# Two attention value groups of a graph put into one run of the next turn, in a two-block graph kernel on Trainium2

## Chip, cores and metric

The kernel runs on one core of one Trainium2 chip. The metric is the device time of one execution in microseconds (us).

## What is computed

32 graphs of 256 nodes with 384 features go through two blocks. The first block has two graph layers with a masked exponential attention, the second has 12 attention heads of 32 features. Both end in a layer norm. Cut to what matters:

```python
def L0(h, adj, W_left, W_right, W_lin, b_lin, ln_a, ln_b):      # two layers
    for l in range(2):
        m_left, m_right = h @ W_left[l].T, h @ W_right[l].T
        u = where_upper(adj, h @ m_left.T, h @ m_right.T) / sqrt(384)
        e = exp(u) * adj
        ctx = (e / (e.sum(2) + 1e-10)) @ (h @ W_lin[l].T + b_lin[l])
        h = relu(layer_norm(ctx, ln_a[l], ln_b[l]))
    return h

def L1(x, adj, Wq, bq, Wk, bk, Wv, bv, beta):                   # 12 heads of 32
    scores = q @ k.T / sqrt(32) + beta * adj, where adj > 0 else -9e15
    return softmax(scores) @ v                                   # heads side by side

x = layernorm(x + L0(x, adj, ...))
x = layernorm(x + L1(x, adj, ...))
```

## The kernel before

Everything of a graph lies in SBUF. The work is a pipeline by hand over the five engines: each engine has its own program (`@block.tensor`, `@block.scalar`, `@block.vector`, `@block.gpsimd`, `@block.sync`), whose order is the order in which the calls stand in its `body` (VectorE: `steps`, with the parts `opening` and `rest`). Engines meet only at semaphores, one for each kind of step; `count(name, g, k)` is the value that stands for the k-th such step of graph g.

A turn t of `body` works on graph t in the second block (`gat`) and on graph n = t + 1 in the first (`gnn`), and on what is left over of graph t - 1 (`older`). Turns 1 to 29 and one more run in a hardware loop; turns -1, 0, 30 and 31 are written out (`bodies`, L249). In the last turn there is no next graph, so TensorE has no projections to fill its time.

The steps that the change and the prediction speak of, as they stand on TensorE:

- `project(0, f)` (L407): products of the next graph, in three matmuls for each exact one (L343 to L345). The first of a turn, `project(0, 0)`, waits for `xt_lo`, the split input that GpSimd makes in `split_x` (L1151).
- `head_scores(h)` (L504, matmuls L511), `head_transpose(h, g)` (L372, matmuls L377): the scores of a head, and the four transposes of its exponentials. The transposes wait for `p_done`, which ScalarE's `heads` gives (exponentials, L696). Scores and transposes share three banks of PSUM in a ring, so that each also waits for the reader of the bank's last use.
- ScalarE (`copy_transposed`, L614) or VectorE copies a transposed head into one of `PT_SLOTS` = 5 slots of `probs_t`; a copy waits until the value group that read the slot before is done.
- `head_values(chunk, g)` (L381, matmuls L393): the value product of four heads (a value group; there are three, chunks 0 to 2), each head in its own 32 columns of the array, into one half of the bank `PV_BANK`. Each of its 8 matmuls runs as two records in the profile.
- ScalarE's `copy_values` (L620) copies the result to `pvt`, `transpose_values` (L398, matmuls L402) turns it into the other half of that bank, VectorE's `read_values` (L791: a reciprocal L794, a product L801) scales it and GpSimd's `add_x1` (L1196) adds x1. One bank and one `pvt` serve all three groups, so each group goes through this chain before the next one starts.
- `transpose_x1(k)` (L472, matmuls L479): transposes of x1, the input of the second block, which VectorE makes in `normalise_x1` (L980) at the end of a chain that starts with `shift_rows` (L949) and `add_x`.

In a turn, group 0 lies between the heads 4 and 5, group 1 behind the scores of head 11, group 2 behind `transpose_x1` of the next turn. The edge between two turns on TensorE therefore reads: scores of head 11, group 1, transposes of head 9, [branch of the loop], `project(0, 0)`, transposes of group 1's result, transposes of heads 10 and 11, `project(0, 1)`.

```python
                for k in range(SC):
                    for quarter in range(HPC):
                        h = chunk * HPC + quarter
                        last = nc.tensor.matmul(psum[quarter * HD:quarter * HD + HD, PV_BANK, 0:S],
```

Of the kernel before, what the change touches and what calls it, by code (L numbers as in the profile page):

```python
# [29 lines left out]
ACT = mybir.ActivationFunctionType  # L30

B, S, D = 32, 256, 384
# [72 lines left out]

PT_SLOTS = 5


STAGING = 4


# [13 lines left out]
def two_block_kernel(nc, x, xt, adj, adjt, w_gnn, b_lin, ln_a, ln_b, ln_cols, w_qkv, bqk_cols, bv, beta, out):  # L125
    ctx = ExitStack()
    with ctx:
# [212 lines left out]
        def _(pe):  # L340
# [40 lines left out]
            def head_values(chunk, g):  # L381


                for h in range(chunk * HPC, chunk * HPC + HPC):
                    name, k = pt_copied(h)
                    if h % HPC == HPC - 1 or name != pt_copied(h + 1)[0]:
                        pe.wait_ge(sig[name], count(name, g, k))
                pe.wait_ge(sig["v_ready"], count("v_ready", g, SC))
                pe.wait_ge(sig["pv_read"], count("pv_read", g, chunk))
                for k in range(SC):  # L390
                    for quarter in range(HPC):
                        h = chunk * HPC + quarter
                        last = nc.tensor.matmul(psum[quarter * HD:quarter * HD + HD, PV_BANK, 0:S],  # L393
                                                v[:, k, h * HD:h * HD + HD],
                                                probs_t[:, h % PT_SLOTS, k, :], start=k == 0, stop=k == SC - 1)
                last.then_inc(sig["pvt_filled"], 1)

            def transpose_values(chunk, g):  # L398

                pe.wait_ge(sig["pvt_copied"], count("pvt_copied", g, chunk + 1))  # L400
                for i in range(SC):
                    last = nc.tensor.transpose(psum[:, PV_BANK, S + i * P:S + (i + 1) * P],  # L402
                                               pvt[:, i * P:(i + 1) * P], ident[:])
                last.then_inc(sig["pv_filled"], 1)

            def body(t, n, gat, gnn, more, older):
# [197 lines left out]
        def _(act):  # L604
# [9 lines left out]
            def copy_transposed(h, g):  # L614
                act.wait_ge(sig["pt_filled"], count("pt_filled", g, h + 1))
                act.wait_ge(sig["pvt_filled"], count("pvt_filled", g, (h - PT_SLOTS) // HPC + 1))
                nc.scalar.activation(probs_t[:, h % PT_SLOTS, :, :].rearrange("p k s -> p (k s)"),  # L617
                                     ring("pt", h), ACT.Copy).then_inc(sig["pt_act"], 1)

            def copy_values(chunk, g):  # L620
                act.wait_ge(sig["pvt_filled"], count("pvt_filled", g, chunk + 1))
                act.wait_ge(sig["pv_filled"], count("pv_filled", g, chunk))
                nc.scalar.activation(pvt[:], psum[:, PV_BANK, 0:S], ACT.Copy).then_inc(sig["pvt_copied"], 1)

            def body(t, n, gat, gnn, more, older):
# [75 lines left out]
                if older:  # L701
                    copy_transposed(HEADS - 2, t - 1)
                if older:
                    copy_transposed(HEADS - 1, t - 1)

# [59 lines left out]
                copy_head(8)  # L765
                heads(10)
                heads(11)
                if gat:
                    copy_values(1, t)
                copy_head(9)  # L770

# [9 lines left out]
        def _(dve):  # L781
# [8 lines left out]

            def read_values(chunk, g):  # L791

                dve.wait_ge(sig["p_done"], count("p_done", g, HPC * chunk + HPC))
                nc.vector.reciprocal(recip[:, chunk], psums[:, :, chunk * HPC:chunk * HPC + HPC, :])\  # L794
                    .then_inc(sig["recip_ready"], 1)
                dve.wait_ge(sig["recip_ready"], count("recip_ready", g, chunk + 1))
                dve.wait_ge(sig["pv_filled"], count("pv_filled", g, chunk + 1))
                if chunk == 0:
                    dve.wait_ge(sig["out_stored"], count("out_stored", g, 0))
                dst = last_values[:] if chunk == DC - 1 else o[:, :, chunk * P:(chunk + 1) * P]  # L800
                nc.vector.tensor_tensor(dst.rearrange("p i (g d) -> p i g d", d=HD),  # L801
                                        psum[:, PV_BANK, S:2 * S].rearrange("p (i g d) -> p i g d", i=SC, d=HD),
                                        recip[:, chunk].broadcast_to([P, SC, HPC, HD]), ALU.mult)\
                    .then_inc(sig["pv_read"], 1)
# [19 lines left out]
            def steps(t, n, gat, gnn, more, older):  # L824
# [155 lines left out]
                def normalise_x1():  # L980
                    if not gat:
                        return
                    dve.wait_ge(sig["root_ready"], count("root_ready", t, LAYERS + 1))
                    dve.wait_ge(sig["x1t_filled"], count("x1t_filled", t, 0))
                    dve.wait_ge(sig["z_ready"], count("z_ready", t, -1))
# [44 lines left out]
                def heads(*steps):  # L1030
                    if not gat:
                        return
                    for k in steps:
                        head_max(k)
                        h = k - T_LAG
                        if h in PT_ON_VECTOR:
                            dve.wait_ge(sig["pt_filled"], count("pt_filled", t, h + 1))
                            dve.wait_ge(sig["pvt_filled"], count("pvt_filled", t, (h - PT_SLOTS) // HPC + 1))
# [21 lines left out]
                def rest():  # L1060
                    own[0] = 0
                    first_weight(3)
                    query_key(0)
                    if older:
                        read_values(2, t - 1)
                    if not gat:
# [38 lines left out]
                    heads(10)  # L1105
                    if gat:
                        read_values(0, t)
                    if not gat:
# [29 lines left out]
            rest()  # L1138
            read_values(1, B - 1)
            read_values(2, B - 1)  # L1140
            out_stats(B - 1)
# [3 lines left out]
        def _(pool):  # L1145
# [50 lines left out]
            def add_x1(g, chunk):  # L1196
# [3 lines left out]
                added = x1[:, :, cols]  # L1200
                if chunk == DC - 1:
                    added = last_values[:]
# [19 lines left out]
            def body(t, n, gat, gnn, more, older):  # L1222
# [19 lines left out]

                if older:
# [64 lines left out]
```

## Time and profile before

| | |
|---|---|
| time, median of 3 runs | 1780.63 us (1779.7 to 1780.7) |
| profiled execution | 1781.28 us, its span 1779.1 us |
| mean granted clock of TensorE | 0.988 |
| busy: TensorE matmuls | 1737.8 us (98%) |
| busy: VectorE | 1391.2 us (78%) |
| busy: ScalarE | 1008.8 us (57%) |
| busy: GpSimd | 581.1 us (33%) |
| DMA queues | hardware_dynamic (132096 packets), and two for instructions (14 and 13 packets) |

The span goes from the first to the last instruction, the execution's own time also has what lies around it. A busy share says only how long an engine had something in work; records of matmuls overlap, so the distance between the starts of two records tells what a matmul costs. A timeline row gives the start, the time from the first start to the last end, and in square brackets the idle time before it with what ended that.

### The profile page before, as it was taken

How to read it: one execution, taken by the hardware profiler on the slowest of the kernel's cores; microseconds unless marked ns; L12 is line 12 of the kernel's file. 1: busy time of each engine (PE TensorE's matmuls, PEld its weight loads, DVE VectorE, ACT ScalarE, POOL GpSimd, SP SyncE). 2: the span in 40 equal slices, each digit the busy share in tenths (PEclk: the TensorE clock that was granted, in tenths of full speed). 3: DMA queues.
4: the chain of work that ended last, by engine and by line, in shares of the span. 5: the costliest groups of instructions: out<-in, count | busy, mean ns of one | idle time of the engine just before them, and what ended most of it. 6: DMA issues, size and time to landing. Idle time of an engine off the chain costs nothing.

```text
span 1779.1 us, 45800 instructions
## 1 busy us (share of the span) xinstructions
PE 1737.8 (98%) x13338; PEld 1642.5 (92%) x13338; DVE 1391.2 (78%) x4365; ACT 1008.8 (57%) x2860; POOL 581.1 (33%) x902
## 2 busy tenths in 40 slices
PE   8999999999999999999999999999999999999975
PEld 7999999999999999999999999999999999999964
DVE  4778778878778878778878778878778878778873
ACT  3366655566655566655566655566655566655554
POOL 2223324333324333324333324333324333324312
PEclk8999999999999999999999999999999999999987
DMA  5123232223232223232223332223232223232212
GB/s 180 41 67 91 77 86 62 71 71 91 77 86 61 72 71 91 77 86 60 71 72 91 77 86 60 71 72 91 77 86 59 72 72 91 77 85 60 72 46 71
DMA packets 132123, 136.74 MB, mean 77 GB/s; under 512 B 21632, under 2 KB 119680, under 8 KB 132096
## 3 DMA queue, kind: packets, MB, share of 16 engines
q1 hardware_dynamic: 132096, 136.41, 28.5%
q8 instruction: 14, 0.23, 0.1%
q14 instruction: 13, 0.11, 0.0%
HBM read 48.24 MB, written 12.58 MB: 34 GB/s over the span
## 4 chain that ended last, share of the span: by engine, by line
PE 95%; DVE 2%; SPq 1%; issue 1%; POOL 1%; ACT 0%; DMA 0%; POOLq 0%; DVEq 0%; ACTq 0%
PE psum L343 24%; PE psum L345 23%; PE psum L344 23%; PE psum L377 10%; PE psum L393 5%; PE psum L511 5%; PE psum L479 1%; PE psum L468 1%; PE psum L402 1%; SPq L280 1%; PE psum L364 0%; POOL act_lo_sb L1161 0%; DMA out<-o_sb 0%; DVE w_lo_sb L822 0%; ACT w_hi_sb L611 0%
## 5 line engine op out<-in xcount | busy, mean ns | idle before, releaser
L696 ACT ACTIVATE probs_sb<-scores_sb,neg_max_sb 128x256 f32<-128x256 f32 x768 | 381.8, 500 | 117.0 <-DVE neg_max_sb L1025 117.0
L1025 DVE CUSTOM_DVE_ANT_0 scores_sb<-psum,amask_sb 128x256 f32<-128x256 f32 x768 | 291.2, 419 | 121.6 <-PE psum L511 103.5
L343 PE MATMUL psum<-act_hi_sb,w_hi_sb 128*128 128x256 f32 x1152 | 337.7, 293 | 6.5 <-issue 4.2
L345 PE MATMUL psum<-act_hi_sb,w_lo_sb 128*128 128x256 f32 x1152 | 327.1, 284 | 0.0
L344 PE MATMUL psum<-act_lo_sb,w_hi_sb 128*128 128x256 f32 x1152 | 326.9, 284 | 0.0
L377 PE MATMUL psum<-ident_sb,probs_sb 128*128 128x128 f32 x1536 | 233.3, 278 | 4.1 <-ACT probs_sb L696 2.3
L343 PEld LDWEIGHTS psum<-act_hi_sb,w_hi_sb 128*128 128x128 f32 x1152 | 221.4, 192 | 7.7 <-issue 6.2
L344 PEld LDWEIGHTS psum<-act_lo_sb,w_hi_sb 128*128 128x128 f32 x1152 | 221.7, 192 | 0.0
L345 PEld LDWEIGHTS psum<-act_hi_sb,w_lo_sb 128*128 128x128 f32 x1152 | 221.3, 192 | 0.0
L617 ACT ACTIVATE probs_t_sb<-psum 128x512 f32<-128x512 f32 x320 | 186.1, 592 | 48.9 <-PE psum L377 48.9
L377 PEld LDWEIGHTS psum<-ident_sb,probs_sb 128*128 128x128 f32 x1536 | 179.4, 141 | 33.3 <-issue 14.5
L685 ACT ACTIVATE qk_sb<-psum,bqk_col_sb 128x256 fp32r<-128x256 f32 x192 | 80.8, 472 | 196.4 <-PE psum L345 196.4
L1005 DVE SCALAR_TENSOR_TENSOR qk_sb<-psum,bqk_col_sb,qk_sb 128x256 fp32r<-128x256 f32 x192 | 84.1, 479 | 113.9 <-ACT qk_sb L685 106.6
L636 ACT ACTIVATE n_hi_sb<-psum 128x512 fp32r<-128x512 f32 x192 | 113.7, 592 | 97.9 <-PE psum L345 96.1
L343 PE MATMUL psum<-x1t_hi_sb,w_hi_sb 128*128 128x256 f32 x576 | 166.7, 289 | 0.7 <-DVE x1t_lo_sb L996 0.7
L345 PE MATMUL psum<-x1t_hi_sb,w_lo_sb 128*128 128x256 f32 x576 | 163.3, 283 | 0.0
L344 PE MATMUL psum<-x1t_lo_sb,w_hi_sb 128*128 128x256 f32 x576 | 163.2, 283 | 0.0
L1159 POOL CAST act_hi_sb<-xt_raw_sb 128x256 fp32r<-128x256 f32 x96 | 38.3, 399 | 381.7 <-DVE e_lo_sb L884 379.2
L511 PE MATMUL psum<-qk_stack_sb 96*128 96x256 f32 x768 | 158.9, 302 | 1.8 <-ACT probs_t_sb L617 1.5
L696 ACT ACTIVATION_READ_ACCUMULATOR probs_sb<-scores_sb,neg_max_sb 128x1 f32 x768 | 144.8, 189 | 0.0
L852 DVE TENSOR_TENSOR n_lo_sb<-psum,n_hi_sb 128x512 fp32r<-128x512 f32 x192 | 128.8, 684 | 14.4 <-ACT n_hi_sb L636 11.3
L511 PEld LDWEIGHTS psum<-qk_stack_sb 96*128 96x128 f32 x768 | 119.0, 191 | 16.4 <-issue 14.8
(111 smaller groups left out, 4479.4 us busy)
## 6 DMA issues: line engine op xcount, KB each, us to landing
qk_stack_sb<-qk_sb SPq DMA_DIRECT2D x1152, 64.0 KB, 2.0
xt_raw_sb<-xt SPq DMA_DIRECT2D x32, 384.0 KB, 3.4
x_rows_sb<-x SPq DMA_DIRECT2D x32, 384.0 KB, 3.0
out<-o_sb SPq DMA_DIRECT2D x32, 384.0 KB, 2.7
adj_rows_sb<-adj SPq DMA_DIRECT2D x32, 256.0 KB, 2.6
adjt_rows_sb<-adjt SPq DMA_DIRECT2D x32, 256.0 KB, 2.6
scores_sb<-w_gnn SPq DMA_DIRECT2D x2, 576.0 KB, 6.8
probs_sb<-w_gnn SPq DMA_DIRECT2D x2, 576.0 KB, 8.2
```

What stands on the lines that cost most here:

```text
L343: nc.tensor.matmul(dst, a_hi, b_hi, start=first, stop=False)
L344: nc.tensor.matmul(dst, a_hi, b_lo, start=False, stop=False)
L345: return nc.tensor.matmul(dst, a_lo, b_hi, start=False, stop=last)
L377: last = nc.tensor.transpose(ring("pt", h)[:, k * S + i * P:k * S + (i + 1) * P], probs[:, h % 3, i, k * P:(k + 1) * P], ident[:])
L393: last = nc.tensor.matmul(psum[quarter * HD:quarter * HD + HD, PV_BANK, 0:S], v[:, k, h * HD:h * HD + HD], probs_t[:, h % PT_SLOTS, k, :], ...
L511: last = nc.tensor.matmul(ring("qk", h)[:, i * S:(i + 1) * S], qk_stack[0:3 * HD, chunk % 2, slot, 0, i * P:(i + 1) * P], qk_stack[0:3 * H ...
L617: nc.scalar.activation(probs_t[:, h % PT_SLOTS, :, :].rearrange("p k s -> p (k s)"), ring("pt", h), ACT.Copy).then_inc(sig["pt_act"], 1)
L636: nc.scalar.activation(n_hi[:, f, :], bank, ACT.Copy).then_inc(sig["proj_hi"], 1)
L696: last = nc.scalar.activation(probs[:, k % 3, i, :], scores[:, k % 3, i, :], ACT.Exp, bias=neg_max[:, k, i:i + 1], scale=-1.0, accum_out=p ...
L852: nc.vector.tensor_tensor(lo, bank, hi.bitcast(F32), ALU.subtract).then_inc(sig["proj_lo"], 1)
L1005: last = nc.vector.scalar_tensor_tensor(qk[:, c, 3 * i, :], shared("qk", c)[:, i * S:(i + 1) * S], bqk_col[:, i * DC + c:i * DC + c + 1], ...
L1025: last = nc.vector.tensor_tensor_reduce(out=scores[:, h % 3, i, :], in0=ring("qk", h)[:, i * S:(i + 1) * S], in1=amask[:, i, :], scale=-1. ...
```

## The change

Group 1 moves from the end of its turn to the next turn, directly in front of group 2. The two results lie in the two halves of `PV_BANK` (`values_at`) and in two `pvt` buffers, and are transposed into the half that they came from. `with_bank` makes the readers of group 1 wait for group 2 as well, since both write the same bank. Head 9 is transposed with heads 10 and 11. With eight slots for transposed heads only heads 8 to 11 take over a slot, from group 0 (`slot_freed`). VectorE takes both reciprocals and both reads in front of its part of the query and key, and GpSimd keeps two thirds of x1 (`keep_x1`) where it kept one. In the last turn the old places stay, but for head 9, which is transposed in front of group 1. The space that is set apart for dynamic DMA is set to 4096.

```diff
-PT_SLOTS = 5
+PT_SLOTS = 8
+def slot_freed(h):
+    return 1 if h >= PT_SLOTS else 0
...
-        pvt = sb("pvt", [P, S])
+        pvt = sb("pvt", [P, 2, S])
-        last_values = sb("last_values", [P, SC, P])
+        new_values = sb("new_values", [P, SC, 2 * P])
...
+        def values_at(chunk):
+            return psum[:, PV_BANK, chunk // 2 * S:(chunk // 2 + 1) * S]
+        def with_bank(chunk, g):
+            alone = chunk == 0 or isinstance(g, int) and g == B - 1
+            return chunk + 1 if alone else DC
...
             def transpose_values(chunk, g):
-                pe.wait_ge(sig["pvt_copied"], count("pvt_copied", g, chunk + 1))
+                pe.wait_ge(sig["pvt_copied"], count("pvt_copied", g, with_bank(chunk, g)))
...
                 project(0, 0)
                 if older:
-                    transpose_values(1, t - 1)
-                    head_transpose(HEADS - 2, t - 1)
-                if older:
-                    head_transpose(HEADS - 1, t - 1)
+                    for h in range(HEADS - 3, HEADS):
+                        head_transpose(h, t - 1)
                 project(0, 1)
...
                 if older:
+                    head_values(1, t - 1)
                     head_values(2, t - 1)
                 query_key(0)
                 if older:
+                    transpose_values(1, t - 1)
                     transpose_values(2, t - 1)
...
                 head_scores(11)
-                if gat:
+                if not gnn:
+                    transpose_head(9)
                     head_values(1, t)
-                transpose_head(9)
...
                 if older:
+                    copy_values(1, t - 1)
                     copy_values(2, t - 1)
...
                 def opening():
-                    if older:
-                        read_values(1, t - 1)
                     shift_rows()
...
                     first_weight(3)
+                    if older:
+                        for chunk in (1, 2):
+                            sums_inverted(chunk, t - 1)
+                        for chunk in (1, 2):
+                            read_values(chunk, t - 1)
                     query_key(0)
-                    if older:
-                        read_values(2, t - 1)
...
             def keep_x1(g):
-                cols = slice((DC - 1) * P, D)
+                cols = slice(P, D)
...
-                if older:
-                    add_x1(t - 1, 1)
                 if gat:
                     inverse_root(mv, root, t, "var_ready", LAYERS + 1, "var_shifted", "root_ready")
                 mask_exponentials()
                 if older:
+                    add_x1(t - 1, 1)
                     add_x1(t - 1, 2)
...
-    nc = bacc.Bacc("TRN2", target_bir_lowering=False, num_devices=1)
+    nc = bacc.Bacc("TRN2", target_bir_lowering=False, num_devices=1, dynamic_dma_scratch_size=4096)
```

The first place is TensorE at the end of the loop's body, before (line numbers are those of each kernel; `qk_stack_sb` are the scores of head 11, `v_sb` a value group, `ident_sb,probs_sb` the transposes of head 9):

```order
L370 REGISTER_ALU [waits stacked11]
L511 MATMUL psum<-qk_stack_sb 128x256 [waits pt_act]
L511 MATMUL psum<-qk_stack_sb 128x256
L393 MATMUL psum<-probs_t_sb,v_sb 32x256 [waits pv_read,v_ready,pt_act]
L393 MATMUL psum<-probs_t_sb,v_sb 32x256 x7
L370 REGISTER_ALU [waits p_done]
L377 MATMUL psum<-ident_sb,probs_sb 128x128 [waits max_done]
L377 MATMUL psum<-ident_sb,probs_sb 128x128 x3
L253 REGISTER_ALU
L253 COMPARE_AND_BRANCH
```

The same place of TensorE in the change:

```order
L384 REGISTER_ALU [waits stacked11]
L526 MATMUL psum<-qk_stack_sb 128x256 [waits pt_act]
L526 MATMUL psum<-qk_stack_sb 128x256
L267 REGISTER_ALU
L267 COMPARE_AND_BRANCH
```

The value group and the transposes of head 9 have left the end of the body; behind the scores of head 11 comes the loop's branch at once.

The second place is TensorE between the transposes of x1 (`x_sb`) and the first query and key (`x1t`), before:

```order
L479 MATMUL psum<-ident_sb,x_sb 128x128 [waits proj_lo]
L479 MATMUL psum<-ident_sb,x_sb 128x128
L387 REGISTER_ALU
L388 ISA [waits pt_act]
L393 MATMUL psum<-probs_t_sb,v_sb 32x256 [waits pv_read,v_ready]
L393 MATMUL psum<-probs_t_sb,v_sb 32x256 x7
L236 REGISTER_ALU
```

The same place of TensorE in the change:

```order
L494 MATMUL psum<-ident_sb,x_sb 128x128 [waits proj_lo]
L494 MATMUL psum<-ident_sb,x_sb 128x128
L401 REGISTER_ALU
L402 ISA [waits pt_act]
L404 ISA [waits v_ready]
L408 MATMUL psum<-probs_t_sb,v_sb 32x256 [waits pv_read]
L408 MATMUL psum<-probs_t_sb,v_sb 32x256 x7
L401 REGISTER_ALU
L408 MATMUL psum<-probs_t_sb,v_sb 32x256 [waits pv_read,v_ready,pt_act]
L408 MATMUL psum<-probs_t_sb,v_sb 32x256 x7
L241 REGISTER_ALU
```

Group 1 now stands in front of group 2, with no other matmul between them.

The third place is VectorE's opening in the loop (`ln_a`: end of the layer before, `recip` and `o_sb`: group 1, `ln_b`: `shift_rows`, `x_rows`: `add_x`), before:

```order
L945 SCALAR_TENSOR_TENSOR c_sb<-c_sb,mv_sb,ln_a_bc_sb 128x384
L789 REGISTER_ALU
L794 RECIPROCAL recip_sb<-psums_sb 128x8 [waits p_done,vec_step]
L796 REGISTER_ALU
L801 TENSOR_TENSOR o_sb<-psum,recip_sb 128x2x128 [waits pv_filled,recip_ready]
L954 SCALAR_TENSOR_TENSOR c_sb<-c_sb,scale_sb,ln_b_bc_sb 128x384 x2
L964 SCALAR_TENSOR_TENSOR c_sb<-c_sb,x_rows_sb 128x768 [waits x_loaded,rows_shifted]
```

The same place of VectorE in the change:

```order
L966 SCALAR_TENSOR_TENSOR c_sb<-c_sb,mv_sb,ln_a_bc_sb 128x384
L805 REGISTER_ALU
L975 SCALAR_TENSOR_TENSOR c_sb<-c_sb,scale_sb,ln_b_bc_sb 128x384 [waits vec_step]
L975 SCALAR_TENSOR_TENSOR c_sb<-c_sb,scale_sb,ln_b_bc_sb 128x384
L985 SCALAR_TENSOR_TENSOR c_sb<-c_sb,x_rows_sb 128x768 [waits x_loaded,rows_shifted]
```

The reciprocal and the read of group 1 are gone from here, and with them the wait for its transposes.

## Rows read from the trace of the kernel before

**Rows 1.** The page: the chain that ended last, by engine.
```profile
PE 95%; DVE 2%; SPq 1%; issue 1%; POOL 1%; ACT 0%; DMA 0%; POOLq 0%; DVEq 0%; ACTq 0%
```

**Rows 2.** Timeline of TensorE at one edge: start, us, engine, line.
```profile
855.97 0.48 PE L511 MATMUL psum<-qk_stack_sb 96*128 96x256 f32 x2
856.29 0.34 PE L343 MATMUL psum<-lin_hi_sb,e_hi_sb 128*128 128x386 f32 x1
...
857.35 0.60 PE L377 MATMUL psum<-ident_sb,probs_sb 128*128 128x128 f32 x4
857.71 0.48 PE L511 MATMUL psum<-qk_stack_sb 96*128 96x256 f32 x2
858.23 1.07 PE L393 MATMUL psum<-probs_t_sb,v_sb 128*32 128x256 f32 x16
859.23 0.66 PE L377 MATMUL psum<-ident_sb,probs_sb 128*128 128x128 f32 x4
...
861.88 0.38 PE L402 MATMUL psum<-ident_sb,pvt_sb 128*128 128x128 f32 x2
862.10 1.04 PE L377 MATMUL psum<-ident_sb,probs_sb 128*128 128x128 f32 x8
862.89 0.37 PE L343 MATMUL psum<-act_hi_sb,w_hi_sb 128*128 128x256 f32 x1
```

**Rows 3.** Timeline of TensorE: two passes of a value group; 36 matmuls' first, next.
```profile
874.74 0.40 PE L393 MATMUL psum<-probs_t_sb,v_sb 128*32 128x256 f32 x4
...
874.74 0.61 PE L393 MATMUL psum<-probs_t_sb,v_sb 128*32 128x256 f32 x8
...
879.87 0.28 PE L343 MATMUL psum<-x1t_hi_sb,w_hi_sb 128*128 128x256 f32 x1
...
884.18 0.34 PE L343 MATMUL psum<-w_hi_sb,x1t_hi_sb 128*128 128x384 f32 x1
```

**Rows 4.** Timelines: end of head 11's exponentials on ScalarE; a wait of TensorE for head 0's.
```profile
860.89 0.18 ACT L696 ACTIVATION_READ_ACCUMULATOR probs_sb<-scores_sb,neg_max_sb 128x1 f32 x1
...
890.76 0.19 ACT L696 ACTIVATION_READ_ACCUMULATOR probs_sb<-scores_sb,neg_max_sb 128x1 f32 x1
...
890.73 0.28 PE L345 MATMUL psum<-act_hi_sb,w_lo_sb 128*128 128x256 f32 x1
891.00 0.65 PE L377 MATMUL psum<-ident_sb,probs_sb 128*128 128x128 f32 x4
```

**Rows 5.** Timelines of VectorE and TensorE from the edge to the transposes of x1.
```profile
864.10 0.20 DVE L794 RECIPROCAL recip_sb<-psums_sb 128x8 f32<-128x8 f32 x1
...
864.68 1.14 DVE L954 SCALAR_TENSOR_TENSOR c_sb<-c_sb,scale_sb,ln_b_bc_sb 128x384 f32<-128x384 f32 x2
...
870.80 0.56 DVE L864 TENSOR_TENSOR u_sb<-psum,umask_sb 128x384 f32<-128x384 f32 x1 [0.27 <-PE psum L345]
...
871.63 0.87 DVE L988 TENSOR_SCALAR x_sb<-c_sb,mv_sb,root_sb 128x384 f32<-128x384 f32 x2
872.70 0.56 DVE L852 TENSOR_TENSOR lin_lo_sb<-psum,lin_hi_sb 128x384 fp32r<-128x384 f32 x1 [0.20 <-ACT lin_hi_sb L638]
...
873.54 0.82 PE L479 MATMUL psum<-ident_sb,x_sb 128*128 128x128 f32 x6
874.28 1.07 PE L393 MATMUL psum<-probs_t_sb,v_sb 128*32 128x256 f32 x16
```

**Rows 6.** Timeline of GpSimd: last split of x; the root behind the copy of x1.
```profile
857.74 0.73 POOL L1161 TENSOR_TENSOR act_lo_sb<-xt_raw_sb,act_hi_sb 128x256 fp32r<-128x256 f32 x1
...
861.57 0.83 POOL L1227 TENSOR_TENSOR root_sb<-mv_sb,half_sb 128x2 f32<-128x2 f32 x1 [2.07 <-DVE mv_sb L907]
```

**Rows 7.** Timeline of TensorE in the last turn: transposes of x1, value group 2.
```profile
1725.44 1.54 PE L479 MATMUL psum<-ident_sb,x_sb 128*128 128x128 f32 x6 [8.45 <-DVE x_sb L988]
1726.92 1.94 PE L393 MATMUL psum<-probs_t_sb,v_sb 128*32 128x256 f32 x16
```

**Rows 8.** The loop's branch on TensorE's sequencer: ns min/median/max, first and last start.
```profile
L253 PEldq COMPARE_BRANCH  x1: 208/208/208, 858.5 to 858.5; - x1
```

More of the change, by code:

```diff
@@ L388, in head_values @@
                 pe.wait_ge(sig["v_ready"], count("v_ready", g, SC))
-                pe.wait_ge(sig["pv_read"], count("pv_read", g, chunk))
+                read = 1 if chunk == 2 and with_bank(1, g) == DC else chunk
+                pe.wait_ge(sig["pv_read"], count("pv_read", g, read))
                 for k in range(SC):
@@ L392, in head_values @@
                         h = chunk * HPC + quarter
-                        last = nc.tensor.matmul(psum[quarter * HD:quarter * HD + HD, PV_BANK, 0:S],
+                        last = nc.tensor.matmul(values_at(chunk)[quarter * HD:quarter * HD + HD, :],
                                                 v[:, k, h * HD:h * HD + HD],
@@ L398, in transpose_values @@
             def transpose_values(chunk, g):
-                pe.wait_ge(sig["pvt_copied"], count("pvt_copied", g, chunk + 1))
+                pe.wait_ge(sig["pvt_copied"], count("pvt_copied", g, with_bank(chunk, g)))
                 for i in range(SC):
-                    last = nc.tensor.transpose(psum[:, PV_BANK, S + i * P:S + (i + 1) * P],
-                                               pvt[:, i * P:(i + 1) * P], ident[:])
+                    last = nc.tensor.transpose(values_at(chunk)[:, i * P:(i + 1) * P],
+                                               pvt[:, chunk % 2, i * P:(i + 1) * P], ident[:])
                 last.then_inc(sig["pv_filled"], 1)
@@ L620, in copy_values @@
             def copy_values(chunk, g):
-                act.wait_ge(sig["pvt_filled"], count("pvt_filled", g, chunk + 1))
-                act.wait_ge(sig["pv_filled"], count("pv_filled", g, chunk))
-                nc.scalar.activation(pvt[:], psum[:, PV_BANK, 0:S], ACT.Copy).then_inc(sig["pvt_copied"], 1)
+                act.wait_ge(sig["pvt_filled"], count("pvt_filled", g, with_bank(chunk, g)))
+                act.wait_ge(sig["pv_filled"], count("pv_filled", g, max(chunk - 1, 0)))
+                nc.scalar.activation(pvt[:, chunk % 2, :], values_at(chunk), ACT.Copy).then_inc(sig["pvt_copied"], 1)
             def body(t, n, gat, gnn, more, older):
@@ L701, in body @@
                 if older:
-                    copy_transposed(HEADS - 2, t - 1)
-                if older:
-                    copy_transposed(HEADS - 1, t - 1)
+                    for h in range(HEADS - 3, HEADS):
+                        copy_transposed(h, t - 1)
                 def copy_head(h):
@@ L766, in body @@
                 heads(10)
+                if not gnn:
+                    copy_head(9)
                 heads(11)
-                if gat:
+                if not gnn:
                     copy_values(1, t)
-                copy_head(9)
             for m in range(3):
@@ L789, in own_step, with sums_inverted @@
                 dve.wait_ge(vec_step, graph * VEC_STEPS + own[0])
-            def read_values(chunk, g):
+            def sums_inverted(chunk, g):
                 dve.wait_ge(sig["p_done"], count("p_done", g, HPC * chunk + HPC))
@@ L795, in read_values @@
                     .then_inc(sig["recip_ready"], 1)
+            def read_values(chunk, g):
                 dve.wait_ge(sig["recip_ready"], count("recip_ready", g, chunk + 1))
-                dve.wait_ge(sig["pv_filled"], count("pv_filled", g, chunk + 1))
+                dve.wait_ge(sig["pv_filled"], count("pv_filled", g, with_bank(chunk, g)))
                 if chunk == 0:
                     dve.wait_ge(sig["out_stored"], count("out_stored", g, 0))
-                dst = last_values[:] if chunk == DC - 1 else o[:, :, chunk * P:(chunk + 1) * P]
+                if chunk == 1:
+                    dve.wait_ge(sig["z_ready"], count("z_ready", g, 0))
+                dst = new_values[:, :, (chunk - 1) * P:chunk * P] if chunk else o[:, :, 0:P]
                 nc.vector.tensor_tensor(dst.rearrange("p i (g d) -> p i g d", d=HD),
-                                        psum[:, PV_BANK, S:2 * S].rearrange("p (i g d) -> p i g d", i=SC, d=HD),
+                                        values_at(chunk).rearrange("p (i g d) -> p i g d", i=SC, d=HD),
                                         recip[:, chunk].broadcast_to([P, SC, HPC, HD]), ALU.mult)\
@@ L984, in normalise_x1 @@
                     dve.wait_ge(sig["x1t_filled"], count("x1t_filled", t, 0))
[L985 removed]
+                    dve.wait_ge(sig["z_ready"], count("z_ready", t, 1 - DC))
                     dve.wait_ge(sig["x1_kept"], count("x1_kept", t, 0))
@@ L1106, in rest @@
                     if gat:
+                        sums_inverted(0, t)
                         read_values(0, t)
@@ L1138, in _ @@
             rest()
-            read_values(1, B - 1)
-            read_values(2, B - 1)
+            for chunk in (1, 2):
+                sums_inverted(chunk, B - 1)
+                read_values(chunk, B - 1)
             out_stats(B - 1)
@@ L1200, in add_x1 @@
                 added = x1[:, :, cols]
-                if chunk == DC - 1:
-                    added = last_values[:]
+                if chunk > 0:
+                    added = new_values[:, :, (chunk - 1) * P:chunk * P]
                     pool.wait_ge(sig["x1_kept"], count("x1_kept", g, 1))
```

5 lines of the change are left out of this document (2 added, 3 removed).

## The prediction

> **What bounds the kernel now.** I read four views: the chain of waits for the engine that bounds, TensorE's timeline for one turn of the loop, the timelines of VectorE, ScalarE and GpSimd in the same turn, and last the final turn, which has no second graph beside it. TensorE is 95% of the chain that ended last [rows 1]. Inside the loop its matmuls follow each other with hardly a gap. So a turn costs what TensorE's stream costs, and the change is worth what it takes out of that stream, unless something else becomes late in its place. I use short names: S11 for the scores of head 11 (L511), T9 to T11 for the transposes of heads 9 to 11 (L377), V0 to V2 for the value groups (L393), VT1 and VT2 for the transposes of their results (L402), P00 and P01 for the first two projections, X for the transposes of x1 (L479).
>
> **The edge between two turns, before.** From S11 at 857.71 to P01 at 862.89 it is 5.18 us: S11 takes 0.52 until V1 starts, V1 1.00, T9 and P00 together 2.65, VT1 0.22, T10 and T11 0.79 [rows 2]. Where matmuls follow the scores directly, the two score matmuls take 0.32 (855.97 to 856.29), not 0.52 [rows 2].
>
> What V1 itself needs is less than its 1.00. A value group is 16 records in 4 passes of 4 that run side by side on 32 columns each. Two passes end at 875.14 and 875.35 (874.74 + 0.40 and + 0.61), so one pass is 0.21 to 0.22, and four are 0.86 [rows 3]. Going into V1 costs 0.20 (0.52 - 0.32), coming out 0.14 (1.00 - 0.86), and the run of transposes behind it lasts 0.66 where an undisturbed one lasts 0.60 [rows 2]. That is 0.40 us for one visit to the 32-column form, and it is what a second group in the same run does not pay.
>
> **The edge after.** S11 to P00 is then 0.32. P00 is 18 matmuls at 0.12 (36 of them take 4.31 us [rows 3]), 2.16. T9 to T11 are 12 transposes; ten of them take 0.22 + 0.79 = 1.01 now, and two more 0.22, so 1.23 [rows 2]. The sum is 3.71, against 5.18: -1.47 us.
>
> **What moves to the place behind X.** V1 in front of V2 adds four passes, +0.86, and VT1 beside VT2 adds two transposes, +0.22. Together +1.08. The turn's net is -1.47 + 1.08 = **-0.39 us**.
>
> **A wait that this opens: T11.** T11 needs the exponentials of head 11, which ScalarE ends at 861.07 (860.89 + 0.18) [rows 4]. Before, T11 came at 862.5 [rows 2], so nobody waited. In the new order T11 is due at 857.71 + 0.32 + 2.16 + 8 x 0.11 = 861.07, and its weights should be loading a matmul earlier. The trace shows such a wait at T0: ScalarE ends at 890.95 (890.76 + 0.19), the transposes were due at 890.85 and start at 891.00, 0.05 after ScalarE, and their run lasts 0.65 and not 0.60 [rows 4]. For T11 this gives a start at 861.12 instead of 861.07 and 0.05 to 0.07 of refilling: +0.12. Behind T11 on TensorE stands P01, and everything moves with it. The bounds are 0 (ScalarE is 0.1 earlier) and 0.25 (0.1 later). With it a turn saves **0.27 us**.
>
> **Is VectorE in time?** TensorE reaches X 1.47 - 0.12 = 1.35 us earlier, counted from S11, and V1 is no longer in front of X to fill time. Before, x1 was ready at 872.50 and X began at 873.54; the third pair of X also needs the low part of P04, which was ready at 873.26, for a pair due at 873.98: 0.7 to spare, of which the weight load takes 0.1 [rows 5]. VectorE must therefore come 0.75 earlier. The change takes the reciprocal and the read of V1 out of its opening: 864.68 - 864.10 = 0.58 [rows 5]. The rest comes from two waits that now end sooner because they hang on TensorE and on what follows it: 0.27 for the first bilinear product and 0.20 for ScalarE's high part of P04 [rows 5]. Together 0.58 + 0.27 + part of 0.20 is 0.85 to 1.05, so I cost X at nothing, with 0.1 to 0.3 us to spare. This is the thinnest cover of the whole argument. What is late next, if it fails, is X.
>
> **The smaller edits.** P00 now starts at 858.03, and its third part, 0.72 later at 858.75, needs the last split of x, which GpSimd ends at 858.47: 0.2 to spare [rows 6]. ScalarE copies V1 and V2 one after the other while TensorE works through the first query and key, 18 matmuls or 2.16, and VectorE now reads both in front of its own query and key. What hides this is the context product and 4.31 us of query and key behind it [rows 3]: only the third of these needs the bank that VectorE then frees. Without that cover the cost would be VectorE's 0.58 once a turn. The doubled copy of x1 on GpSimd adds less than the 0.73 that an operation with two inputs takes there, in front of a wait of 2.07 [rows 6]; the add of V1 moves behind GpSimd's mask work of the same turn, in front of a root that waits for VectorE. Without that wait it would cost up to 0.73. Eight slots take waits away from the copies; the trace shows none there, so 0. The smaller scratch for dynamic DMA: the page lists no queue that would use it, so 0. No DMA is moved.
>
> **How often.** The edge between turns is passed 31 times (graphs 0 to 30), 30 of them beside a next graph. 30 x 0.27 = 8.1 us.
>
> **The last edge and the tail.** In the last turn TensorE stands idle 8.45 us in front of X, and V2 behind it lasts 1.94 where 1.07 is usual [rows 2, 7]. V1, which used to lie in that idle time, now follows X: four passes at up to twice 0.215, +1.7 at most. Against it the read of V1 leaves VectorE's chain (-0.58), and in the tail T9 no longer stands between V1 and VT1 (-0.4 or more). I take 0, with -1 and +1 as bounds.
>
> **Sum.** The profiled execution took 1781.28 us, of which 1779.1 is the span; that is 0.65 above the median of the three runs, 1780.63. 1781.28 - 8.1 is 1773.2, and on the median 1780.63 - 8.1 = **1772.5 us**. A measurement of this kernel can tell about 0.2%, 3.6 us, from no change.
>
> **Rivals.**
> *T11 does not wait.* If ScalarE is 0.1 us earlier in the new order, a turn saves 0.39, 30 turns 11.8: 1768.8 us. For it: half of the wait is the difference of two nearly equal times. Against it: nothing in front of head 11's exponentials is taken away, as VectorE's read of V0 and its context row still stand before them. Chance 0.16.
>
> *X waits for VectorE; this is the slower side.* Its place is X, its price what VectorE does not gain. If the opening moved by nothing, X would come 0.75 late and a turn would cost 0.75 - 0.27 = +0.48: 1795 us. The point from which it decides is a gain of 0.48 on VectorE: below that the kernel is slower, above 0.75 this rival vanishes. For it: the thin cover, and that V1 was work which TensorE could do while x1 was being made. Against it: the 0.58 alone is above 0.48, and it is certain as two instructions are gone. Chance 0.18: 0.12 for a partial loss (1774 to 1781), 0.06 for slower.
>
> *The loop's branch comes out from cover.* TensorE's branch stood behind V1 and T9; it now stands behind S11 alone. In the trace it begins at 858.5 and takes 0.21 [rows 8], and P00 begins on time 1.1 us later, so the whole way round takes between 0.3 and 1.1 us. S11's second matmul begins at 857.91; if the branch is taken only then, P00, due at 858.03, is up to 1.0 late: between 1769 and 1799 us, and a middle of 0.5 gives 0.5 - 0.39 = +0.11, 1784 us. Against it: TensorE's sequencer ran ahead of the matmuls wherever no semaphore held it, and S11's own waits end early. Chance 0.08, 0.05 of it slower.
> The Trainium skill ("Runtime: NRT & Kernel Launch", section "Instruction fetch mechanics") says that a taken branch whose target is outside the two pages at hand must fetch it by DMA first. By that rule, with the shortest landing on the profile's page, 2.0 us, P00 would be 2.1 late and the time 1832 us; the trace speaks against it, since the same branch stands in this turn too, and P00 is there 1.1 us after it began.
>
> **How the numbers follow.** The forecast (T11 waits 0.05 to 0.2, X does not) has 0.58 and covers 1770 to 1775 us. Faster by over 0.2% (below 1777.1): 0.58 + 0.16 + 0.05 of the partial loss = 0.79. Within 0.2%: 0.07 of the partial loss and 0.03 of the branch, 0.10. Slower: 0.06 + 0.05 = 0.11. The range reaches from the case without a wait and a good tail, 1767.8, to most of the partial loss, 1778.5. It leaves out the slower cases and a little below.
>
> **What would show it.** Right: turns 53.1 to 53.2 us apart where they were 53.4; S11 to P00 0.32; V1 and V2 as one run of 32 records with 1.86 to the next matmul; T11's run with a wait on ScalarE's exponentials of about 0.1. Wrong: a wait of X or of V1 on VectorE's x1 or its low parts in every turn, a gap between S11 and P00, or a turn still 53.4 us long.

## The result, and the profile after

The changed kernel takes 1775.53 us (median of 9 runs, 1772.55 to 1778.29), the kernel before, on the same chip, 1779.70 (9 runs). The ratio over all these runs is 0.9973, with a 95% interval of [0.9964, 0.9982]: faster by 4.8 us, with 3.2 and 6.4 as the interval's ends (the two medians are 4.2 apart). Forecast were 1772.5 us and a gain of 8.1; the range of 1767.8 to 1778.5 holds the result. The sign was right, and the question for the experiments is where some 40% of the gain stayed.

The page of the changed kernel, its span, busy time and chain by engine:

```profile
span 1773.3 us, 45859 instructions
PE 1732.5 (98%) x13338; PEld 1639.5 (92%) x13338; DVE 1394.4 (79%) x4365; ACT 997.4 (56%) x2860; POOL 575.2 (32%) x902
PE 93%; DVE 2%; SPq 1%; issue 1%; ACT 1%; POOL 1%; DMA 0%; POOLq 0%; DVEq 0%; ACTq 0%
```

The span is 5.8 us shorter than before (1779.1), and TensorE still makes up nearly the whole chain (93% where [rows 1] have 95%). So the change has to be read again from TensorE's stream. I measure a turn from one start of X to the next: 53.41 us before, 53.25 now, each a mean over the 28 turns in the middle. That is -0.16 us a turn, where -0.27 was forecast.

TensorE's timeline at one edge and at the place behind X (start, us, engine, line), which answers to [rows 2]:

```profile
855.75 0.48 PE L526 MATMUL psum<-qk_stack_sb 96*128 96x256 f32 x2
856.07 0.28 PE L357 MATMUL psum<-act_hi_sb,w_hi_sb 128*128 128x256 f32 x1
...
858.24 1.59 PE L391 MATMUL psum<-ident_sb,probs_sb 128*128 128x128 f32 x12
859.58 0.37 PE L357 MATMUL psum<-act_hi_sb,w_hi_sb 128*128 128x256 f32 x1
...
870.10 0.34 PE L359 MATMUL psum<-n_hi_sb,act_lo_sb 128*128 128x384 f32 x1
870.29 0.87 PE L494 MATMUL psum<-ident_sb,x_sb 128*128 128x128 f32 x6
871.09 1.93 PE L408 MATMUL psum<-probs_t_sb,v_sb 128*32 128x256 f32 x32
872.96 0.39 PE L357 MATMUL psum<-x1t_hi_sb,w_hi_sb 128*128 128x256 f32 x1
...
875.20 0.60 PE L417 MATMUL psum<-ident_sb,pvt_sb 128*128 128x128 f32 x4
875.56 0.42 PE L357 MATMUL psum<-lin_hi_sb,e_hi_sb 128*128 128x386 f32 x1
```

Read it by the distances between starts:

| piece | forecast, us | measured, us |
| --- | --- | --- |
| S11 to P00 | 0.32 | 0.32 (855.75 to 856.07) |
| P00 | 2.16 | 2.17 (to 858.24) |
| T9 to T11, with the wait for head 11 | 1.23 + 0.12 | 1.34 (to 859.58) |
| edge, S11 to P01 | 3.83 | 3.83 |
| V1 and V2 in one run | 1.86 | 1.87 (871.09 to 872.96) |
| VT1 and VT2 | 0.22 more than VT2 | 0.36 in all, 0.22 more |
| X and the matmul before it | as before | 0.80 and 0.19, before 0.74 and 0.17 |

Every piece that was priced from the stream came out as forecast, to 0.02 us. T11's wait is where it was expected: ScalarE ends head 11's exponentials at 859.11, and T11's weights begin to load at 859.17.

```profile
858.93 0.18 ACT L711 ACTIVATION_READ_ACCUMULATOR probs_sb<-scores_sb,neg_max_sb 128x1 f32 x1
...
859.17 0.31 PEld L391 LDWEIGHTS psum<-ident_sb,probs_sb 128*128 128x128 f32 x3
```

The row of the table that is wrong is the last one, which was costed at nothing: X is held up. The matmul rows hardly show it, since their modelled ends overlap the next start. It stands on the weight loader (PEld). Its timeline at X, first in the kernel before, then in the changed one:

```profile
873.36 0.75 PEld L479 LDWEIGHTS psum<-ident_sb,x_sb 128*128 128x128 f32 x6
...
869.93 0.19 PEld L359 LDWEIGHTS psum<-n_hi_sb,act_lo_sb 128*128 128x128 f32 x1
870.29 0.64 PEld L494 LDWEIGHTS psum<-ident_sb,x_sb 128*128 128x128 f32 x6 [0.17 <-issue]
```

and, for the line of X alone, what matmuls and loader waited for ahead of it in the whole span:

```profile
L494 PE MATMUL psum<-ident_sb,x_sb x192: 270/273/474, 72.8 to 1720.6; 128*128 128x128 f32 x192
its engine sat idle before it (us, times) until:
  DVE x_sb L1009: 16.2, 2
  issue: 5.2, 28
```

28 times the loader stands still for 0.19 us ahead of X. The other two entries (`x_sb`) are one wait of the last turn, that of the loader and that of the matmuls, as in [rows 7]. "issue" means that the profile names no releaser. X needs x1, which VectorE makes in two halves (L1009). The timelines of VectorE and GpSimd, answering to [rows 5]:

```profile
868.30 0.29 DVE L889 TENSOR_TENSOR u_sb<-u_sb 128x128 f32<-128x128 f32 x1
868.76 1.40 DVE L1009 TENSOR_SCALAR x_sb<-c_sb,mv_sb,root_sb 128x384 f32<-128x384 f32 x2 [0.17 <-POOL root_sb L1195]
870.08 0.55 DVE L873 TENSOR_TENSOR lin_lo_sb<-psum,lin_hi_sb 128x384 fp32r<-128x384 f32 x1
...
869.21 0.74 POOL L1261 TENSOR_TENSOR u_sb<-u_sb,adjt_rows_sb 128x256 f32<-128x256 f32 x1 [0.64 <-ACT u_sb L665]
```

The two halves take 1.40 us, where they took 0.87 before [rows 5]. The group of this line shows that it is one half that became longer:

```profile
L1009 DVE TENSOR_SCALAR x_sb<-c_sb,mv_sb,root_sb x64: 472/483/1011, 70.7 to 1718.9; 128x384 f32<-128x384 f32 x64
```

(minimum, median and maximum in ns; before, the same line, then L988, had 471/476/483.) The second half takes 1.00 us in 28 of the loop's 29 turns. In each of these 28 X's weights begin to load 0.12 to 0.13 us behind its end (870.16 to 870.29 in the rows above), where 0.86 lay between before (872.50 to 873.36): x1 is what X waits for. The long half lies beside GpSimd's product of the next graph's exponentials with the mask (L1261), from 869.21 to 869.95. The second half alone in the changed kernel, then in the kernel before with that product:

```profile
869.16 1.01 DVE L1009 TENSOR_SCALAR x_sb<-c_sb,mv_sb,root_sb 128x384 f32<-128x384 f32 x1
...
872.02 0.47 DVE L988 TENSOR_SCALAR x_sb<-c_sb,mv_sb,root_sb 128x384 f32<-128x384 f32 x1
872.29 0.80 POOL L1237 TENSOR_TENSOR u_sb<-u_sb,adjt_rows_sb 128x256 f32<-128x256 f32 x1 [1.00 <-ACT u_sb L650]
```

Before, the product began 0.27 us behind the second half, and it was the product that was long, 0.80 against a minimum of 0.73. Now it begins 0.05 us behind, and VectorE loses, although its record still begins first.

**The theory from here on.** Two things are lost in a turn: T11's wait for ScalarE (forecast), and X's wait, because GpSimd's mask stretches x1's second half. **Its rival:** VectorE's chain as a whole is late, and the long operation is only where it shows.

### The profile page after: what moved, and what is told of

Same layout as the page of the kernel before. It is cut to its first block, busy times and chain, and to the rows that moved or that the text cites. A ratio compares the mean times of both kernels' runs of the same rounds, so it can differ in the third digit from the quotient of the medians.

```text
span 1773.3 us, 45859 instructions
## 1 busy us (share of the span) xinstructions
PE 1732.5 (98%) x13338; PEld 1639.5 (92%) x13338; DVE 1394.4 (79%) x4365; ACT 997.4 (56%) x2860; POOL 575.2 (32%) x902
## 4 chain that ended last, share of the span: by engine, by line
PE 93%; DVE 2%; SPq 1%; issue 1%; ACT 1%; POOL 1%; DMA 0%; POOLq 0%; DVEq 0%; ACTq 0%
PE psum L357 23%; PE psum L359 23%; PE psum L358 23%; PE psum L391 10%; PE psum L526 5%; PE psum L408 5%; SPq L294 1%; PE psum L494 1%; PE psum L417 1%; PE psum L483 1%; ACT probs_sb L711 0%; POOL act_lo_sb L1185 0%; PE psum L378 0%; DVE scores_sb L1046 0%; DMA xt_raw_sb<-xt 0%
## 5 line engine op out<-in xcount | busy, mean ns | idle before, releaser
L632 ACT ACTIVATE probs_t_sb<-psum 128x512 f32<-128x512 f32 x320 | 182.1, 589 | 19.4 <-PE psum L391 19.4
L357 PE MATMUL psum<-w_hi_sb,act_hi_sb 128*128 128x384 f32 x384 | 131.7, 343 | 0.0
```

Of the source, the lines that this page charges most:

```text
L357: nc.tensor.matmul(dst, a_hi, b_hi, start=first, stop=False)
```

## The experiments

Each gives its median time, the ratio to the kernel before on the same chip with the 95% interval, and the turn, again a mean over 28 turns in the middle of the profiled execution.

**1. GpSimd's mask behind x1** (the changed kernel and one wait):

```diff
                 def mask_exponentials():
...
+                    if gat:
+                        pool.wait_ge(sig["x1_ready"], count("x1_ready", t, 1))
                     for j in range(SC):
                         pool.wait_ge(sig["exp_done"], count("exp_done", n, j + 1))
```

> The changed kernel, with one wait more: GpSimd begins the products of the mask with the exponentials only when VectorE has ended the second half of x1. What is asked: why does x1 come late for X (TensorE's transposes of x1) in the changed kernel? Theory: VectorE's second half of x1 takes 1.00 us instead of 0.47 because GpSimd's mask product now falls on the same time; without the overlap it takes 0.47 to 0.48 again, X's run is back from 800 to about 746 ns, the matmuls in front of it lose their 0.02 to 0.03, and a turn is 53.16 us long where the changed kernel has 53.25: about 2.7 us less over 30 turns. GpSimd's mask ends at most 0.5 us later and nobody waits for it. Rival: x1 is late for a reason of VectorE's own chain and the long operation is only how the wait looks; then the second half stays at about 1.0 us, or it becomes short and X is as late as before, and the turn stays at 53.25. Second rival: the wait is passed on, and the context product or the root that GpSimd makes later becomes late: over 53.30.

1772.32 us, 0.9953 [0.9939, 0.9966]; turn 53.19. x1's two halves and X's weight loads in this kernel:

```profile
867.85 0.87 DVE L1009 TENSOR_SCALAR x_sb<-c_sb,mv_sb,root_sb 128x384 f32<-128x384 f32 x2 [0.17 <-POOL root_sb L1195]
868.64 0.55 DVE L873 TENSOR_TENSOR lin_lo_sb<-psum,lin_hi_sb 128x384 fp32r<-128x384 f32 x1
...
868.97 0.73 POOL L1263 TENSOR_TENSOR u_sb<-u_sb,adjt_rows_sb 128x256 f32<-128x256 f32 x1 [1.31 <-DVE x_sb L1009]
...
869.15 0.75 PEld L494 LDWEIGHTS psum<-ident_sb,x_sb 128*128 128x128 f32 x6
```

The halves are back at 0.87 together, the loader's gap is gone, and X's run is 0.75 again. X's weights now load 0.43 us behind x1's end (867.85 + 0.87 = 868.72, to 869.15). So the overlap with the mask made x1 late, and x1 made X late: the rival falls. The turn gains 0.07 in the mean and not the expected 0.09: half of the 28 turns take 53.15 to 53.17 us, as expected, the others 53.19 to 53.22. The difference is spread over small pieces between S11 and X; its cause stays open.

**2. T11 behind the second projection** (the changed kernel otherwise):

```diff
-                    for h in range(HEADS - 3, HEADS):
+                    for h in range(HEADS - 3, HEADS - 1):
                         head_transpose(h, t - 1)
                 project(0, 1)
+                if older:
+                    head_transpose(HEADS - 1, t - 1)
```

and on ScalarE the copy of head 11 in the same way behind its work on P00.

> The changed kernel, with the transposes of head 11 (T11) moved behind the second projection (P01) on TensorE, and ScalarE's copy of them behind its own work on P00. T9 and T10 stay where they are. Theory: T11's wait of 0.12 us for ScalarE's exponentials goes (T9 and T10 take about 0.80 to 0.85, T11 alone 0.36 to 0.41), but the split run of projections pays up to 0.08 for one change of form more, and X, which already waits for VectorE's x1, takes up what is left: turn 53.20 to 53.25, so no change that can be measured against the changed kernel. Rival: X is bound by what TensorE feeds to VectorE's chain, so that x1 comes earlier by as much as TensorE does: turn 53.13 to 53.17, 2.4 to 3.6 us less.

1776.19 us, 0.9973 [0.9962, 0.9984]; turn 53.26. TensorE at the edge and at X:

```profile
855.63 0.48 PE L526 MATMUL psum<-qk_stack_sb 96*128 96x256 f32 x2
...
858.11 1.04 PE L391 MATMUL psum<-ident_sb,probs_sb 128*128 128x128 f32 x8
858.90 0.37 PE L357 MATMUL psum<-act_hi_sb,w_hi_sb 128*128 128x256 f32 x1
...
861.15 0.60 PE L391 MATMUL psum<-ident_sb,probs_sb 128*128 128x128 f32 x4
861.50 0.36 PE L357 MATMUL psum<-act_hi_sb,w_hi_sb 128*128 128x256 f32 x1
...
869.81 0.34 PE L359 MATMUL psum<-n_hi_sb,act_lo_sb 128*128 128x384 f32 x1
870.17 0.87 PE L494 MATMUL psum<-ident_sb,x_sb 128*128 128x128 f32 x6
```

T9 and T10 take 0.79, T11 0.35, together 1.14 where the one run takes 1.34: the wait is gone, for 0.08 more in the projections, which are split once more. The turn gains nothing all the same. X comes 14.54 us behind S11 (870.17 - 855.63), exactly as in the changed kernel (870.29 - 855.75), and the matmul in front of X now lasts 0.36 to X's start instead of 0.19. What TensorE saves at the edge it stands idle for ahead of X.

**3. Both edits together.**

> Both edits together: GpSimd's mask behind x1, and T11 behind the second projection. Theory (the two waits are two separate losses, and the overlap on VectorE is what holds X): both are gone, turn 53.04 to 53.12, 4 to 6 us less than the changed kernel, about 1770 us where the kernel before has 1780. Rival (x1 comes late for a reason of VectorE's own chain): turn 53.20 to 53.25, no better than the changed kernel.

1769.39 us, 0.9938 [0.9924, 0.9951]; turn 53.03.

```profile
852.99 0.48 PE L526 MATMUL psum<-qk_stack_sb 96*128 96x256 f32 x2
...
867.17 0.34 PE L359 MATMUL psum<-n_hi_sb,act_lo_sb 128*128 128x384 f32 x1
867.34 0.81 PE L494 MATMUL psum<-ident_sb,x_sb 128*128 128x128 f32 x6
868.09 1.72 PE L408 MATMUL psum<-probs_t_sb,v_sb 128*32 128x256 f32 x28
...
920.38 0.82 PE L494 MATMUL psum<-ident_sb,x_sb 128*128 128x128 f32 x6
```

X is 14.35 behind S11, and the next X 53.04 behind this one. The mask alone was worth 0.07, T11 alone nothing, both together 0.22 a turn: the two losses lie one behind the other, and the second takes up what the first gives back. The turn is 0.38 below the kernel before; the forecast without any wait was 0.39. This version beats both kernels, by 11 us (9 to 14) against the one before.

**4. V1 apart from V2.** The changed kernel, but V1 stands alone behind the second projection:

```diff
                 project(0, 1)
+                if older:
+                    head_values(1, t - 1)
                 project(0, 2)
...
                 if older:
-                    head_values(1, t - 1)
                     head_values(2, t - 1)
```

> The changed kernel, but the second value group (V1) stands alone behind the second projection instead of directly in front of the third group V2; slots, copies, waits and the place of their result's transposes stay as in the changed kernel. What is asked: is it the adjacency of the two groups that pays? Theory: a visit to the 32-column form costs about 0.35 to 0.40 us, and two visits are paid again; X, which comes 1.2 us later, no longer waits for VectorE (-0.09): turn 53.25 + 0.26 to 0.31 = 53.51 to 53.56, so slower than the kernel before (53.41) by 3 to 5 us. Rival: the gain comes from T9 standing with T10 and T11 and from P00 following the scores directly, and adjacency is worth nothing: turn 53.16 to 53.25.

1781.23 us, 1.0010 [1.0001, 1.0019]; turn 53.49. The last matmul before V1, V1, and the two behind it:

```profile
865.45 0.28 PE L359 MATMUL psum<-act_hi_sb,w_lo_sb 128*128 128x256 f32 x1
865.66 1.07 PE L408 MATMUL psum<-probs_t_sb,v_sb 128*32 128x256 f32 x16
866.66 0.39 PE L357 MATMUL psum<-act_hi_sb,w_hi_sb 128*128 128x256 f32 x1
866.88 0.28 PE L358 MATMUL psum<-act_lo_sb,w_hi_sb 128*128 128x256 f32 x1
```

The gain of the change is gone, so it lies in the adjacency of the two groups. The turn was expected at 53.51 to 53.56 us and is 0.24 above the changed kernel, one visit to the 32-column form without X's wait of 0.09. Such a visit costs 0.21 - 0.12 = 0.09 going in, 1.00 - 0.86 = 0.14 coming out and 0.22 - 0.12 = 0.10 for the first matmul behind it, 0.33 us, a little under the expected 0.35 to 0.40. At the edge before it was 0.40; going in behind the scores is dearer (0.20) than behind a projection.

**5. Eight slots alone.** The kernel before with `PT_SLOTS = 8` and the smaller scratch.

> The kernel before with eight slots for transposed heads and the smaller scratch for dynamic DMA, and nothing else of the change: order, waits and groups as before. Theory: these two edits cost and bring nothing by themselves, turn 53.41 us, within 0.1% of the kernel before. Rival: freeing a slot held a copy up, so that eight slots alone bring part of the gain: S11 to P01 shorter than 5.18 us, turn up to 0.1 shorter (3 us in all).

1780.53 us, 1.0004 [0.9994, 1.0013]; turn 53.40. Turn and time are those of the kernel before, to about 0.1%: the two edits cost and bring nothing that these runs can tell, as costed.

**6. V1 and V2 in front of X** (the changed kernel, with the three `transpose_x1` behind the two `head_values`).

> The changed kernel with the run of V1 and V2 in front of X instead of behind it. Two things are asked: is X's wait for VectorE's x1 the loss, and what does the run behind X cover? Theory: VectorE's second half of x1 still takes 1.00 us beside GpSimd's mask, but X, 1.86 us later, no longer waits (-0.09). In its place the first query and key, which now follow X directly, wait for ScalarE's and VectorE's copies of the transposed x1: these end 0.93 (first high part) to 2.1 us (last low part) after X begins, where X itself takes 0.75. That costs 0.25 to 0.9 us a turn: 53.4 to 54.1 us, so slower than the changed kernel by 5 to 25 us. Rival: query and key take the parts in the order in which they are ready, nothing is waited for, and only X's wait goes: 53.16.

1796.19 us, 1.0093 [1.0077, 1.0108]; turn 53.97, so 16 us slower than the kernel before.

```profile
879.47 1.93 PE L408 MATMUL psum<-probs_t_sb,v_sb 128*32 128x256 f32 x32
881.34 0.87 PE L494 MATMUL psum<-ident_sb,x_sb 128*128 128x128 f32 x6
882.79 0.39 PE L357 MATMUL psum<-x1t_hi_sb,w_hi_sb 128*128 128x256 f32 x1 [0.58 <-DVE x1t_lo_sb L1017]
```

The first query and key wait for the low part of the transposed x1 and begin 1.45 us after X where X takes 0.75. The value groups behind X hide these copies, and with two groups the cover is larger than it has to be. x1's second half still takes up to 1.00 us in this kernel, and X doesn't care: a stretched operation costs only where someone is waiting for it. Here too the weight loader stands still ahead of X (12.4 us in 30 turns, 0.41 each), though x1 has been ready for 2 us: behind value groups, idle time of the loader is no sign of a wait.

**7. The mask between.** Experiment 3, but the two halves of x1 signal apart (`x1_ready` counts 2 a graph, TensorE waits for 2), and the mask waits for the first:

```diff
                     for i in range(SC):
-                        last = nc.vector.tensor_scalar(x1[:, i, :], c[:, i, :], mv[:, i, 0:1], root[:, i:i + 1],
-                                                       ALU.subtract, ALU.mult)
-                    last.then_inc(sig["x1_ready"], 1)
+                        nc.vector.tensor_scalar(x1[:, i, :], c[:, i, :], mv[:, i, 0:1], root[:, i:i + 1],
+                                                ALU.subtract, ALU.mult).then_inc(sig["x1_ready"], 1)
```

> The kernel with both edits (mask behind x1, T11 behind the second projection), but GpSimd's mask product now waits for the first half of x1 only, so that it begins some 0.25 us into the second half, where in the changed kernel it begins at about the time at which the second half does. What is asked: is it the overlap as such that stretches VectorE's second half to 1.00 us, or who of the two is there first? Theory (the one that is there first keeps the way, as in the kernel before, where GpSimd's mask began 0.27 us behind the second half and it was the mask that took 0.80 instead of 0.73): the second half stays at 0.47 to 0.48, the mask takes 0.75 to 0.80, X does not wait, turn 53.03 to 53.05, 1769 us. Rival (any overlap stretches VectorE): second half 0.7 to 1.0, X late, turn 53.1 to 53.25, 1771 to 1776 us.

1769.26 us, 0.9939 [0.9925, 0.9952]; turn 53.03.

```profile
865.30 0.87 DVE L1013 TENSOR_SCALAR x_sb<-c_sb,mv_sb,root_sb 128x384 f32<-128x384 f32 x2 [0.17 <-POOL root_sb L1198]
...
867.43 0.75 DVE L893 TENSOR_TENSOR u_sb<-u_sb 128x128 f32<-128x128 f32 x1
...
866.03 0.74 POOL L1266 TENSOR_TENSOR u_sb<-u_sb,adjt_rows_sb 128x256 f32<-128x256 f32 x1 [0.92 <-DVE x_sb L1013]
867.30 0.73 POOL L1269 TENSOR_TENSOR e_lo_sb<-u_sb,e_hi_sb 128x256 fp32r<-128x256 f32 x1 [0.53 <-ACT e_hi_sb L676]
```

The product begins at 866.03, 0.34 us into x1's second half, which runs until 866.17, and x1 keeps its 0.87. So it isn't the overlap as such, but who is ahead. The product with the mask, expected at 0.75 to 0.80, took 0.74, just below.

The rows of all runs in which the two overlap show what the loser pays: it ends a fixed time behind the winner. Where VectorE wins, the product ends 0.59 to 0.60 us behind x1's second half, however long it takes for that: 0.74 when it begins 0.34 behind, as here, 0.80 at 0.27, as in the kernel before, 0.98 at 0.09, in one turn of experiment 6:

```profile
176.50 0.47 DVE L1009 TENSOR_SCALAR x_sb<-c_sb,mv_sb,root_sb 128x384 f32<-128x384 f32 x1
176.58 0.98 POOL L1261 TENSOR_TENSOR u_sb<-u_sb,adjt_rows_sb 128x256 f32<-128x256 f32 x1 [0.68 <-ACT u_sb L665]
```

Where GpSimd wins, x1's second half ends 0.22 behind the product. And the two change places not at equal starts: VectorE wins with a lead of 0.09 us (that one turn) and loses with a lead of 0.04 to 0.06, as in the changed kernel. Of another pair the rows above show the same: VectorE's sum at 867.43 (L893), which begins 0.13 us behind a GpSimd operation, takes 0.75 instead of 0.29 (868.30 in the changed kernel) and ends 0.15 behind it. The turn is 53.03 all the same.

## Why the prediction was right in its sign and missed part of its size

- **The edge, S11 to P01: right.** 5.18 to 3.83 us, each piece to 0.02.
- **T11's wait: right.** Its run lasts 1.34 against 1.23 without a wait, forecast 1.35, and the weights came 0.06 behind ScalarE, forecast 0.05. Experiment 2 removes it; experiment 3 shows what it is worth once nothing else holds X: 53.19 to 53.03, 0.16, of which 0.12 stand at the edge (1.34 - 1.14 - 0.08).
- **The place behind X: right.** +0.86 and +0.22. Experiment 4 shows that the gain is the second visit to the 32-column form and not the new places of T9 or P00.
- **"So I cost X at nothing, with 0.1 to 0.3 us to spare": this step failed.** Its first half held. VectorE was to come 0.85 to 1.05 us earlier behind S11, and x1 begins 0.91 earlier (871.63 - 857.71 = 13.92 before [rows 2, 5], 868.76 - 855.75 = 13.01 now). But x1 ends only 0.38 earlier (14.79 to 14.41), because its second half grew from 0.47 to 1.00. I had asked what VectorE waits for, and not what runs beside it. The exponentials of the next graph, and GpSimd's mask behind them, came forward as well, and by more than x1: 14.58 to 13.46 behind S11, 1.12 against 0.91. Those 0.21 us took VectorE's lead over the mask from 0.27 to 0.05 us, too little to win. Without the collision the cover is there: in experiment 1 X's weights load 0.43 behind x1, where 0.13 is what a waiting X shows, so 0.3 to spare, the upper end of the forecast.
- **Which rival it was.** The forecast case (T11 waits, X does not) had 0.58; what came is the partial loss of the second rival, 0.12, for which 1774 to 1781 us were given. Its mechanism was another: not a gain that failed on VectorE's chain, but one stretched operation at its end. That the range holds the result is owed to this allowance, not to an account of the loss. On the scale that the prediction gave (a gain of 0.48 or less: slower, 0.75: no loss) the low part of P04, which stands behind x1 on VectorE, came 0.67 earlier (873.26 - 857.71 = 15.55 [rows 2, 5], 870.08 + 0.55 - 855.75 = 14.88): 0.08 short of the harmless end, and X lost 0.09; the slower side did not come. Of the signs that the prediction named, the first of being wrong is there, a wait of X on x1 in 28 turns; the turn of 53.25 lies between its two cases, and its other signs of being right came.
- **The loop's branch: no cost.** P00 starts 0.32 behind S11, as if no branch stood there. By the rule of the Trainium skill that was weighed there ("Runtime: NRT & Kernel Launch", section "Instruction fetch mechanics": a taken branch to a target outside the two pages at hand must fetch it first), had it applied to this branch, it would have come 2.1 late; no such fetch is waited for in this loop.
- **The sum.** T11 +0.12 was in it. X's wait accounts for 0.09 (0.06 in X's run, 0.02 to 0.03 in the matmul before it). 0.27 - 0.09 = 0.18, measured 0.16; the rest of 0.02 is spread over projections and has no cause that I could show. The profiled spans differ by 5.8 us: from the first X to the last 5.8 (1720.6 - 72.8 now, 1726.6 - 73.0 before), ahead of it 0.2 less, behind it 0.2 more, so the tail gave nothing, as taken. Of the 5.8, the 28 turns in the middle give 4.5 and the first turn, which is written out, 0.8.

## What to carry to other kernels

When a change brings one engine's chain forward, look at what will then run beside each operation on it, not only at what it waits for: a co-runner that came second before may come first now. A gain on the bounding engine is worth only as much as the tightest hand-over behind it allows, so two small losses in a row must be removed together; one alone may show 0. And where a run of matmuls stands next to a wait, ask the weight loader's rows, since overlapping matmul records can hide it, and compare them with a version in which nothing is waited for.

## What the hardware did that I had not expected

VectorE's `tensor_scalar` of 128x384 from SBUF to SBUF takes 0.47 us alone and 1.00 beside a two-input product of GpSimd whose record begins 0.05 us behind its own; with a lead of 0.09 us or more it keeps its 0.47, and the product ends 0.59 to 0.60 us behind it. So 0.04 us in the distance of the two starts decide whether VectorE loses 0.53 us or GpSimd 0.25. A two-input `tensor_tensor` of VectorE, begun 0.13 us behind a GpSimd operation, took 0.75 instead of 0.29.

The Trainium skill ("SBUF — State Buffer", section "Who interferes with whom") says that VectorE and GpSimd share a pair of ports, that `tensor_scalar` can take it in a two-port mode and a `tensor_tensor` with both inputs in SBUF reads through it, and that whoever issues first has it for the whole instruction, while the other "fully blocks". The runs agree in that the loser ends a fixed time behind the winner, 0.22 us (VectorE) or 0.59 to 0.60 us (GpSimd). Who issued first can't be told from the starts of the records, as VectorE's begins 0.05 us ahead in the changed kernel and loses. That it is these ports is the page's word; the runs show only the durations.
